# A fused spectral mixer and mixture-of-experts kernel: rows turned by DMA in the first half and by VectorE in the second

### What is the reference?

```python
# x: (8, 4096, 1024), one x[b] per core
h = layernorm(x)
q, k, v = h @ Wq.T, h @ Wk.T, h @ Wv.T
mem = cumsum(fft(k) * fft(v), axis=rows)
x = x + ifft(mem * conj(fft(q))).real
h = layernorm(x)                       # the second norm
shared = (silu(h @ sw_gate) * (h @ sw_up)) @ sw_down
w = top-2 of softmax(h @ gate_w), renormalised, 8 experts
routed = sum_e w[:, e] * ((silu(h @ ew_gate[e]) * (h @ ew_up[e])) @ ew_down[e])
y = x + shared + routed
```

### Which lines change?

Five things. (1) For chunks 0 to 6 the normed rows are transposed by SyncE's DMA into XLNT2, not by TensorE with a copy on ScalarE; chunk 7 stays as it was. (2) The x tiles of chunk c+2 are loaded in chunk c behind these transposes, not at the end of chunk c-1, and VectorE takes their statistics after the first products and scans. (3) `inverse` of the next chunk runs after each tile of `down` and, for chunks 1 to 6, in a PSUM tile of its own (PC). (4) The 70 later groups of gathered rows are transposed by VectorE in 16 calls of 32x32 blocks, not by a DMA. (5) The projection matrices lie in DRAM in the order of the load, one wait for both Fourier halves is split in two, and the 21 later weight casts are issued within chunks 0 to 5 (3, 4, 4, 4, 3, 3), not 0 to 6.

```diff
+    w_dr = [nc.dram_tensor(nm, [4, 128, 8 * 256], F32, kind="ExternalInput") for nm in ("wk", "wv", "wq")]
...
         def inverse(c, tt):
+            if 1 <= c < 7:
+                if tt:
+                    pe.wait_ge(dve_inv, c * 4 + tt)
+                else:
+                    pe.wait_ge(dve_pos, c)
...
+            to = PC if 1 <= c < 7 else PAIR[tt % 2]
...
         def gate(c):
-            pe.wait_ge(act_t2, c * 4 + 4)
+            if c < 7:
+                pe.wait_ge(d_t2, 64 * c + 64)
+            else:
+                pe.wait_ge(act_t2, 4)
...
             for tl in range(4):
                 down(c, tl)
-            if c < 6:
-                inverse_and_transposes(c + 1)
+                if c < 6 and tl == 2:
+                    transpose1(c + 2, 2)
+                if c < 6 and tl == 3:
+                    transpose1(c + 2, 3)
+                if c < 6:
+                    inverse(c + 1, tl)
+                if c < 6 and tl == 1:
+                    transpose1(c + 2, 0)
+                    transpose1(c + 2, 1)
...
             if c < 7:
                 norms2(c)
+            if c < 7:
+                products(c + 1, 0)
+                scans(c + 1, 0)
             if c < 6:
                 stats1(c + 2)
             if c < 7:
-                products(c + 1, 0)
-                scans(c + 1, 0)
                 products(c + 1, 1)
                 scans(c + 1, 1)
...
+        def turn(q):
+            rows = XG[q % 8][:, 0:1024].rearrange("p (k c) -> p k c", c=128)
+            cols = XGT[q % 2].rearrange("p (k s) -> p k s", s=128)
+            v.wait_ge(d_xg[q % 8], 16 * (q // 8 + 1))
+            for c in range(4):
+                for r in range(4):
+                    t = v.transpose(out=cols[c * 32:(c + 1) * 32, :, r * 32:(r + 1) * 32],
+                                    in_=rows[r * 32:(r + 1) * 32, :, c * 32:(c + 1) * 32])
+            t.then_inc(q_xt, 1)
...
             choose(q)
+            if q + 2 < NQ:
+                turn(q + 2)
...
+        FIRST_CAST = (3, 6, 10, 14, 18, 21, 24)
...
         for c in range(NCH):
+            if c < 7:
+                if c:
+                    sp.wait_ge(pe_gu, 8 * c)
+                for tt in range(4):
+                    sp.wait_ge(dve_n2, c * 4 + tt + 1)
+                    sp.dma_start_transpose(
+                        out=XLNT2[:, :].rearrange("p (k s) -> p k s", s=TC)[:, :, tt * 128:(tt + 1) * 128],
+                        in_=XLN2[:, tt * ROW:tt * ROW + D]).then_inc(d_t2, 16)
+            if 1 <= c < 6:
+                for i in range(4 * c - 4, 4 * c):
+                    sp.wait_ge(d_y[i % 12], 16 * ((c - 1) // 3 + 1))
+                    tile_in(i + 12)
...
-            if c < 5:
-                for i in range(4 * c, 4 * c + 4):
-                    sp.wait_ge(d_y[i % 12], 16 * (c // 3 + 1))
-                    tile_in(i + 12)
...
         for q in range(NQ):
-            if 1 <= q < NQ - 1:
-                rows_turned(q + 1)
```

More of the change, by code:

```diff
@@ L93, in _build @@
     y_d = nc.dram_tensor("y", [S + 128, D], F32, kind="ExternalOutput")
-    w_dr = [nc.dram_tensor(nm, [D, D], F32, kind="ExternalInput") for nm in ("wk", "wv", "wq")]
-    gw_d = nc.dram_tensor("gw", [D, NE], F32, kind="ExternalInput")
+    w_dr = [nc.dram_tensor(nm, [4, 128, 8 * 256], F32, kind="ExternalInput") for nm in ("wk", "wv", "wq")]
+    gw_d = nc.dram_tensor("gw", [128, 8 * NE], F32, kind="ExternalInput")
     sw_dr = [nc.dram_tensor(nm, [D, D], F32, kind="ExternalInput") for nm in ("swg", "swu", "swd")]
@@ L189, in _build @@
     PAIR = [PA, PB]
-    d_cc = sem("d_cc")
+    d_ce = sem("d_ce")
+    d_co = sem("d_co")
     d_cr = sem("d_cr")
@@ L214, in _build @@
     d_xt = [sem("d_xt0"), sem("d_xt1")]
+    q_xt = sem("q_xt")
     d_ht = [sem("d_ht0"), sem("d_ht1")]
@@ L227, in _build @@
     pe_t2 = sem("pe_t2")
+    d_t2 = sem("d_t2")
     act_t2 = sem("act_t2")
@@ L302, in forward_matrices @@
                                 pe.wait_ge(dve_wf if half == 0 else pool_wf, w * 4 + dm // 2 + 1)
+                            if i == 0 and half == 1 and k == 0:
+                                pe.wait_ge(d_co, 16)
                             t = pe.matmul(PAIR[i % 2][:, half * 512:(half + 1) * 512],
@@ L312, in transpose1 @@
                 pe.wait_ge(act_t1, c * 4 + tt - 1)
[L313 to L316, removed]
+            elif c:
+                pe.wait_ge(act_t1, (c - 1) * 4 + tt + 3)
             for k in range(8):
@@ L320, in transpose1, with transpose2 @@
             t.then_inc(pe_t1, 1)
-        def transpose2(c, tt):
-            pe.wait_ge(dve_n2, c * 4 + tt + 1)
+        def transpose2(tt):
+            pe.wait_ge(dve_n2, 28 + tt + 1)
             if tt >= 2:
-                pe.wait_ge(act_t2, c * 4 + tt - 1)
-            elif c < 7:
-                pe.wait_ge(act_t1, (c + 1) * 4 + tt + 3)
+                pe.wait_ge(act_t2, tt - 1)
             else:
-                pe.wait_ge(act_t2, 6 * 4 + tt + 3)
+                pe.wait_ge(act_t1, 28 + tt + 3)
             for k in range(8):
@@ L344, in spectra @@
                     pe.wait_ge(act_m, 15 + p)
+                elif c == 1:
+                    pe.wait_ge(dve_inv, 3 + p)
                 else:
-                    pe.wait_ge(dve_inv, (c - 1) * 4 + 3 + p)
+                    pe.wait_ge(dve_acc, (c - 2) * 4 + 3 + p)
                 for half in range(2):
@@ L352, in spectra @@
                 t.then_inc(pe_sp, 1)
-                if c and 3 <= p <= 6:
-                    transpose2(c - 1, p - 3)
                 if c and p == 8:
@@ L358, in inverse @@
         def inverse(c, tt):
-            if tt >= 2:
+            if 1 <= c < 7:
[3 more added lines that the diff above has]
+                    pe.wait_ge(dve_pos, c)
+            elif tt >= 2:
                 pe.wait_ge(dve_inv, c * 4 + tt - 1)
@@ L362, in inverse @@
                 pe.wait_ge(act_sp, 11 + tt)
-            elif c < 7:
-                pe.wait_ge(dve_acc, (c - 1) * 4 + 3 + tt)
             else:
                 pe.wait_ge(dve_hu, 6 * 8 + 5 + tt)
+            to = PC if 1 <= c < 7 else PAIR[tt % 2]
             for half in range(2):
@@ L371, in inverse @@
                     s = half * 4 + k
-                    t = pe.matmul(PAIR[tt % 2][:, half * 512:(half + 1) * 512],
+                    t = pe.matmul(to[:, half * 512:(half + 1) * 512],
                                   VB[:, s * TC + tt * 128:s * TC + (tt + 1) * 128],
@@ L375, in inverse @@
             t.then_inc(pe_inv, 1)
[L377 to L386, removed]
         def gate(c):
-            pe.wait_ge(act_t2, c * 4 + 4)
+            if c < 7:
+                pe.wait_ge(d_t2, 64 * c + 64)
+            else:
+                pe.wait_ge(act_t2, 4)
             if c:
                 pe.wait_ge(dve_lg, c)
+            if 1 <= c < 7:
+                pe.wait_ge(dve_inv, c * 4 + 4)
             for tt in range(4):
@@ L437, in down @@
             t.then_inc(pe_dn, 1)
-        pe.wait_ge(d_cc, 32)
+        pe.wait_ge(d_ce, 16)
         forward_matrices((0, 1))
@@ L458, in tensor @@
                 for tt in range(4):
-                    transpose2(7, tt)
+                    transpose2(tt)
                 gate(7)
@@ L501, in tensor @@
         for q in range(NQ):
-            pe.wait_ge(d_xt[q % 2], 16 * (q // 2 + 1))
+            if q < 2:
+                pe.wait_ge(d_xt[q], 16)
+            else:
+                pe.wait_ge(q_xt, q - 1)
             j, i = q // NG, q % NG
@@ L535, in t1, with t2 @@
             act.copy(out=spread(XLNT1, tt), in_=tr(tt % 2)).then_inc(act_t1, 1)
-        def t2(c, tt):
-            act.wait_ge(pe_t2, c * 4 + tt + 1)
+        def t2(tt):
+            act.wait_ge(pe_t2, tt + 1)
             act.copy(out=spread(XLNT2, tt), in_=tr(tt % 2)).then_inc(act_t2, 1)
@@ L563, in sp @@
                 act.copy(out=BIG[:, b * 1024:(b + 1) * 1024], in_=PAIR[p % 2][:, :]).then_inc(act_sp, 1)
[L564 to L569, removed]
+                if c and p in (7, 8):
+                    sums(c, 0, 2 * p - 14)
+                if c == 0 and p in (8, 9):
+                    sums(0, 1, 2 * p - 16)
         def matrix(i):
@@ L581, in scalar @@
             matrix(i)
-            if i in (21, 22):
-                sums(0, 1, 2 * i - 42)
+            if i in (17, 19):
+                sums(0, 0, i - 17)
         sp(0, 8, 12)
@@ L591, in scalar @@
                 for tt in range(4):
-                    t2(7, tt)
+                    t2(tt)
             for fm in range(8):
@@ L686, in norms1, with inv @@
                                       RSTD[0][:, tt:tt + 1], OP.subtract, OP.mult), dve_n1, i + 1)
-        def inv(c):
-            for tt in range(4):
+        def inv(c, first, last):
+            for tt in range(first, last):
                 i = c * 4 + tt
@@ L692, in inv @@
                 after()
+                src = PC if 1 <= c < 7 else PAIR[tt % 2]
                 xa = xt(i).rearrange("p (a b) -> p a b", b=512)
```

(64 more changed lines are left out.)

### Where does the old version spend its time?

How to read it: one execution, slowest core, us unless ns; L and a number is a source line. 1 busy time by engine, 2 the same in 40 slices (tenths; PEclk the granted TensorE clock), 3 DMA queues, 4 the chain that set the end, 5 groups by cost and what they waited for, 6 DMA issues and landing times.

```text
span 1704.1 us, 22524 instructions; the slowest of 8 cores (1672.3 to 1704.1 us)
## 1 busy us (share of the span) xinstructions
PE 1585.9 (93%) x7760; PEld 721.6 (42%) x7760; DVE 719.4 (42%) x1323; ACT 417.7 (25%) x521; POOL 609.1 (36%) x514
## 2 busy tenths in 40 slices
PE   5888999999999999999978999989999999999996
PEld 2334444444444444444433444434444444444442
DVE  3668677677777767667531111111111111111110
ACT  2343314141332414232101221212122121222221
POOL 4501222203030222201433544545455455545452
PEclk9899999999999999999889999999999999999998
DMA  9999996997959596968887899899999989899774
GB/s 256 261 144 125 106 173 98 158 140 116 168 93 181 78 160 98 154 95 194 182 205 129 125 163 214 148 186 169 183 200 171 212 152 216 155 197 189 128 124 75
DMA packets 267823, 269.25 MB, mean 158 GB/s; under 512 B 190976, under 2 KB 203392, under 8 KB 266816
## 3 DMA queue, kind: packets, MB, share of 16 engines
q0 software_dynamic: 81712, 131.25, 54.0%
q1 hardware_dynamic: 175632, 98.82, 29.5%
q10 hardware_dynamic: 10368, 37.75, 6.7%
HBM read 667.30 MB, written 122.55 MB: 463 GB/s over the span
## 4 chain that ended last, share of the span: by engine, by line
PE 66%; DMA 16%; DVE 6%; issue 5%; POOL 3%; SPq 2%; ACT 1%; another core or an unknown queue 1%; DVEq 0%; POOLq 0%; ACTq 0%
PE PA L515 12%; PE PB L515 10%; PE PC L497 10%; DMA RING<-wg,EVT 9%; PE PA L350 8%; PE PB L350 7%; PE PA L417 6%; PE PB L417 5%; DMA y<-RING 2%; PE PA L434 2%; PE PB L434 2%; DMA RING<-x 2%; DMA xs<-XLN,DEST 1%; DVE RING L695 1%; POOL y L1234 1%
## 5 line engine op out<-in xcount | busy, mean ns | idle before, releaser
L1097 DVE TENSOR_TENSOR XLNT<-SSB,PB 128x1024 bf16<-128x1024 bf16 x72 | 88.0, 1222 | 676.6 <-PE PB L515 676.6
L515 PE MATMUL PA<-RING,BIG 128*128 128x512 bf16 x1152 | 271.8, 391 | 44.8 <-DMA RING<-wg,EVT 33.6
L497 PE MATMUL PC<-RING,XLNT 128*128 128x512 bf16 x1152 | 262.1, 381 | 3.1 <-DMA RING<-wdn,EVT 3.1
L515 PE MATMUL PB<-RING,BIG 128*128 128x512 bf16 x1152 | 260.4, 379 | 0.1
L515 PEld LDWEIGHTS PA<-RING,BIG 128*128 128x128 bf16 x1152 | 113.3, 100 | 196.4 <-issue 74.8
L350 PE MATMUL PA<-XLNT,RING 128*128 128x512 bf16 x768 | 176.7, 384 | 9.6 <-DVE RING L698 5.8
L350 PE MATMUL PB<-XLNT,RING 128*128 128x512 bf16 x768 | 173.6, 379 | 0.0
L497 PEld LDWEIGHTS PC<-RING,XLNT 128*128 128x128 bf16 x1152 | 113.1, 98 | 140.5 <-issue 6.0
L515 PEld LDWEIGHTS PB<-RING,BIG 128*128 128x128 bf16 x1152 | 112.7, 98 | 136.3 <-issue 0.6
L623 ACT ACTIVATE SSB<-PA 128x1024 bf16<-128x1024 f32 x72 | 73.7, 1024 | 245.2 <-PE PA L515 192.3
L1225 POOL DMA_INDIRECT RING<-wu,EVT x72 | 72.0, 999 | 146.2 <-PE PB L515 111.2
(11 more groups left out here) (168 smaller groups left out, 1732.3 us busy)
## 6 DMA issues: line engine op xcount, KB each, us to landing
RING<-x SPq DMA_DIRECT2D x32, 512.0 KB, 16.3
wg<-ewg POOLq DMA_DIRECT2D x8, 2048.0 KB, 30.5
wu<-ewu POOLq DMA_DIRECT2D x8, 2048.0 KB, 50.6
wdn<-ewd POOLq DMA_DIRECT2D x8, 2048.0 KB, 39.6
y<-RING SPq DMA_DIRECT2D x32, 512.0 KB, 16.0
RING<-wg ACTq DMA_DIRECT2D x24, 512.0 KB
RING<-wu ACTq DMA_DIRECT2D x24, 512.0 KB
RING<-wdn ACTq DMA_DIRECT2D x24, 512.0 KB
```

Of the source, the lines that this page charges most:

```text
L497: t = pe.matmul(PC[:, dh * 512:(dh + 1) * 512], HGT[q % 2][:, k * 128:(k + 1) * 128], slot(q, DOWN + k * 1024 + dh * 512), start=(k == 0), ...
L515: t = pe.matmul(PAIR[which][:, h * 512:(h + 1) * 512], XGT[q % 2][:, k * 128:(k + 1) * 128], slot(q, (GATE, UP)[which] + k * 1024 + h * 51 ...
L1097: v.tensor_tensor(HG[q % 2], SSB[:, :], PAIR[1][:, :], OP.mult).then_inc(q_hu, 1)
```

### How fast was the old version?

| | |
|---|---|
| time, median of 3 runs | 1703.35 us (1693.4 to 1737.32) |
| the profiled execution, time | 1706.1 us |
| its span on the slowest core | 1704.1 us (cores 1672.3 to 1704.1) |
| PE busy | 1585.9 us, 93% |
| DVE, ACT, POOL busy | 719.4, 417.7, 609.1 us |
| mean granted TensorE clock of that core | 0.977 |
| first 60 us: PE busy | 36.56 us, DMA share 0.89 |
| 200 to 770 us (chunks): PE busy, DMA share | 555.75 us of 570, 0.85 |
| 770 to 1700 us: PE busy, DMA share | 866.47 us of 930, 0.93 |

### What was expected?

The prediction took TensorE to bound the kernel in both halves, chunks and experts. From 1703 us it subtracted gains of 49 and added 25 for late x, giving about 1680 us, range 1642 to 1722.

### Faster or slower?

Run time went up by 5.7%.

The changed kernel takes 1796.1 us, median of 4 runs (1788.08 to 1812.42), against 1700.69 us before: ratio 1.0566, 95% interval 1.0501 to 1.0631, so 5.7% slower. All eight cores are late alike: 1768.4 to 1786.1 us in the profiled execution, mean 1778.9, against 1672.3 to 1704.1, mean 1689.8. Some executions of any of these kernels fall into a slower state, with the cores of one die at a lower clock; all ratios here leave them out.

What follows compares the result with a forecast made beforehand.

Steps and rivals of the forecast that it cites:

- the way to the other side: Chunks: transposes crawl between cast packets, gate and x wait 20 us in each of five; about 1750 us; slower by over 2%: 0.19.
- x loaded late, 25 us: Chunks: x loads follow the second norm's transposes, land about 14 to 20 us later; 5 us stall in each of five chunks.
- Transposes off TensorE and inverses in a tile of their own, 24 us: Chunks: 224 of 256 second-norm transposes leave TensorE, 14 us; inverses stop waiting for a PSUM pair in six chunks, 10 us.
- the 10 us forecast: Chunks: inverses and the first spectrum behind them no longer wait for VectorE to free a PSUM pair, in six of eight.
- the 14 us for the transposes: Chunks: gain from removing 224 of 256 second-norm transposes from TensorE, 17.9 of 20.4 us busy, partly overlapped with matmuls.
- The start, 8 us: Kernel start: the first matmul's 13.4 us wait for the second Fourier half goes; first weights then set it; 8 us gained.
- The experts, 17 us: Expert stage: half the transposes leave DMA for VectorE, halving the 33.6 us of waits for gate weights; 17 us gained.

### Why was the prediction wrong?

The prediction was 1680 us, 1642 to 1722; the kernel took 1796. It forecast a gain of 49 us and a cost of 25.

**The main cause.** The second norm's DMA transposes share the DMA engines with GpSimd's weight casts and last as long as the casts do. Four of them took 5.4 us of SyncE's queue where no cast was under way and 40 to 44 us where 4.4 to 4.8 MB of casts were; the gate matmuls, which need the transposed rows, stood 119.8 us in six waits, and the matmuls behind each wait ran 2 to 3 us longer at the lower clock, about 15 us more. With three casts in a chunk and the first of them held until the transposes had landed, and the transposes kept, the kernel took 1697.2 us (ratio to before 1.002, 0.990 to 1.014) and its gate waits fell to 10.7 us on the same core. With the same three casts not held it took 1768.8 us.

**The step that failed.** The sum had no term for the time that a DMA transpose takes: it had the transposes start as the second norm ends, let that shift the loads of x by 14 to 20 us, and gave the gate, which needs their result, no wait. That term measured 119.8 us of waits and about 15 us of slow matmuls. The prediction had named the right mechanism as the way to the other side, transposes crawling between cast packets and 20 us lost in each of five chunks, with 1750 us; but it gave everything slower by over 2% a chance of 0.19 and ended its range at 1722 us. No row of the kernel before tells how long a transpose lasts beside a cast. What could have been read beforehand is that it would run beside one: a cast was issued in every chunk just as the second norm began (at 253.2 us, the norm at 253.4), and from 200 to 770 us GpSimd's queue (q0) held 64.7% of the DMA engines' time.
```profile
q0 software_dynamic: 22637, 50.57, 64.7%
q1 hardware_dynamic: 6336, 23.07, 20.0%
```

**x loaded late, 25 us.** This path cost next to nothing in the changed kernel. VectorE waited 141.1 us for x, because the loads stood behind the held transposes in SyncE's queue, but PE under 2 us for the top-2: the gate's wait hid it, and the tiles landed fast (median 6.5 us), as the casts were done by then. With TensorE doing the transposes again, casts and x ran together and the top-2 cost PE 16.9 us in four waits. With the casts held, VectorE waited 2.6 us for x in all. So x being late cost something only where it was loaded beside casts, and the change's x order is not the cause of the loss.

**Transposes off TensorE and inverses in a tile of their own, 24 us.** This held. Where no gate waited, a chunk took 93.4 us with both parts (casts held, core 4) against 97.0 before, 3.6 us less, 22 us over six chunks; in the changed kernel's one chunk without a wait it was 93.8. On core 4 the waits around the inverses fell from 16.7 to 8.3 us, against the 10 us forecast; the rest fits the 14 us for the transposes, which no run has alone.

**The start, 8 us.** Mis-sized: the first gate, less its wait, came at 172.4 us against 176.3, mean of eight cores, 4 us earlier, and on core 4 1 us; in the three other kernels with this start it came 1 to 6 us earlier. The wait for the second Fourier half, 13.4 us, became one of 10.2 for the first half, and on core 4 the waits for the combined weights grew from 11.6 to 15.3 us.

**The experts, 17 us.** Mis-sized: at most 8 us in the changed kernel, mean of eight cores, and 9 with the gathered rows turned on VectorE and nothing else changed, both against one profiled execution that was longer than others of the same kernel; the timed runs with that part alone show no gain (ratio 0.995, 0.983 to 1.008), and their mean spans about 2 us. The 33.6 us of waits for gate weights were those of the worst core; over the cores they went from 27.5 to 19.7 us.

**What the sum left out.** The end of the chunk stage, from the top-2 of chunk 6 to the first expert matmul, took 98.1 us against 113.4 on core 4, and 99.8 against 109.8 as the mean of eight cores. Part of it is the schedule of the casts, which the change ends with chunk 5: with three casts a chunk, to chunk 6, and all else kept, the mean was 105.6 us. A wait in that stretch goes with it: PE's for the second norm of chunk 7 was 11.6 us before, 1.8 in the changed kernel and 5.9 with three casts a chunk, on core 4. What shortened the other 4 us was not tried.

So on core 4 the first expert matmul came 98 us later: 120 of waits and 15 of slow matmuls, less 22, 15 and 1, is 97.

With the transposes put back on TensorE, and the rest of the change kept, the time was 1706.6 us (ratio 1.005, 0.996 to 1.014). The kernel with the casts held is no faster than before by its slowest core. Its mean span of eight cores is 1669.8 to 1676.8 us in three executions against 1678.8 to 1683.1 in four, about 7 us or 0.4% less; the 31 us between the two traces on core 4 (1661.7 against 1693.0) overstate it.

### What carries over to other kernels?

Before moving work to a DMA queue that lies on the critical path, look at which other queues have packets in flight at that moment and how long one of those packets takes; the price of a transfer in small packets was set by them here and not by its bytes. If the other traffic can wait, hold it behind the small transfer's semaphore: here spreading the casts more evenly was worth some 30 us (1796.1 to 1768.8) and one wait on GpSimd some 70 us more. And price a DMA from a stretch with the same neighbours; where the kernel has none, put the term into the sum as a guess and let the range reach it. Last, read a small gain from the mean of all cores and from several executions: one core of one trace showed 31 us where the means show 7.

### What did the runs show of the hardware?

A DMA transpose of 128x1024 bf16 from SBUF to SBUF lands 3.3 us after its issue on free engines, four in a row in 5.4 us of queue time, and up to 42.2 us beside casts. It is about 1056 packets (4224 for four). Beside casts the two queues moved one packet each in turn by count (1610 and 1607 in 28 us), of 256 bytes in 31 ns and of 2 KB in 266 ns. While the engines are busy, the issue itself is held, up to 20.7 us for one instruction, so everything behind it in the same queue waits as well: the x tiles here were issued 44 us after the first transpose.

VectorE turns 128x1024 bf16 in 16 block transposes of 435 ns, 7.0 us. Beside it GpSimd's DMA issues kept their length (on core 4 997 and 1002 ns for two of the expert loads before, 996 and 995 ns after).

The granted clock was 0.50 from 400 to 423 us, in which PE did nothing, and in its first matmuls behind the wait, and 1.00 from 429 us on. It was also 0.81 on two cores of one execution for 130 us in which PE was busy 99% or more; what lowered it there is not shown.
